# Attention output turned by DMA transposes and multiplied in three fp16 products; row maxima as pairs of 64-row products

## What was changed

Three things are changed together. The maxima are made from high terms alone: each product contracts 64 rows, and products go in pairs of equal size, one from rows of the own half and one from rows of the other half of the core's 128 (a second copy of Q's high terms, QD, lies there), into two PSUM banks; a pair waits until both maxima of the pair before it are reduced. The result y is split by DVE into fp16 high and low parts, each half of a pair of heads is turned by two DMA transposes on the SP queue, and ACT's copy and TensorE's transposes are gone. The output product is three fp16 products for each 128 rows, with w_out scaled and split at the start; the scale is taken back when the output is added to X.

```diff
-MAXES = [(i, k0, min((i + 1) * P - k0, 512)) for i in range(QT) for k0 in range(0, (i + 1) * P, 512)]
+MAXES = [(0, 0, 128), (4, 512, 128), (1, 0, 256), (5, 512, 256), (2, 0, 384), (6, 512, 384),
+         (3, 0, 512), (4, 0, 512), (5, 0, 512), (6, 0, 512), (7, 0, 512), (7, 512, 512)]
+assert sorted(MAXES) == [(i, k0, min((i + 1) * P - k0, 512)) for i in range(QT) for k0 in range(0, (i + 1) * P, 512)]
 assert len(MAXES) == NC
-MAX_AT = [2, 2, 1, 2, 1, 2, 1, 1, 0, 0, 0, 0]
+MAX_AT = [2, 2, 0, 2, 0, 2, 2, 2, 0, 0, 0, 0]
...
+        QD = [sb(f"QD{g}", [P, T], FP16) for g in range(2)]
...
-        ypT = sb("ypT", [P, 2, 512])
+        yh = sb("yh", [P, 2, 4, P], FP16)
+        yl = sb("yl", [P, 2, 4, P], FP16)
+        yhT = sb("yhT", [P, 2, 4, P], FP16)
+        ylT = sb("ylT", [P, 2, 4, P], FP16)
...
+                sp.wait_ge(high_done, 4 * n + 2)
+                for s in range(2):
+                    own, other = halves_of(s)
+                    sp.dma_start(QD[g][other, :], QH[own, :]).then_inc(qk_stack[s], 16)
...
+            def turn_y(n, half):
+
+                wait(sp, o_ps, 2 * n + half - 1)
+                sp.nop(nofuse=True)
+                sp.wait_ge(y_done, 4 * n + 3 + half)
+                sp.nop(nofuse=True)
+                for dst, src in ((yhT, yh), (ylT, yl)):
+                    sp.dma_start_transpose(dst[:, half, :, :], src[:, half, :, :].rearrange("p i d -> p (i d)")).then_inc(yT_done[half], 16)
+
+            def pair(n, g, more, first=False):
+
+                if not first:
+                    turn_y(n - 1, 1)
                 build_qk(n + 1, 1 - g)
                 if more:
                     load_weights(n + 2)
-                for s in range(2):
-                    build_qm(n + 1, s)
+                build_qm(n + 1, 0)
+                turn_y(n, 0)
+                build_qm(n + 1, 1)
...
-            pool.tensor_scalar(wo[:, :, :], wo[:, :, :], vunscale[:, 0:1], None, ALU.mult).then_inc(wo_scaled, 1)
+            pool.tensor_scalar(wo[:, :, :], wo[:, :, :], woscale[:, 0:1], None, ALU.mult).then_inc(wo_scaled, 1)
+            pool.wait_ge(wo_scaled, 1)
+            pool.tensor_copy(wo_h[:, :, :], wo[:, :, :]).then_inc(wo_scaled, 1)
+            pool.wait_ge(wo_scaled, 2)
+            pool.tensor_tensor(wo_l[:, :, :], wo[:, :, :], wo_h[:, :, :], ALU.subtract).then_inc(wo_scaled, 1)
...
-                if not first and t == COPY_Y_AT:
-                    copy_yT(act, n - 1, s)
...
-        def copy_yT(act, n, half):
-
-            act.wait_ge(yT_ps, 2 * n + half + 1)
-            act.activation(ypT[:, half, :], ps_yT, ACT.Copy).then_inc(yT_done, 1)
...
-            elif part == 1:
-                wait(pe, yT_done, 2 * n - 3)
...
-        def max_chunk(pe, n, g, s, t):
-            i, k0, cols = MAXES[t]
+        def max_pair(pe, n, g, s, t):
+
             k = NC * (2 * n + s) + t
+            own, other = (slice(0, HS), slice(HS, P)) if s == 0 else (slice(HS, P), slice(0, HS))
             if t == 0:
-                pe.wait_ge(qk_stack[s], 64 * n + 64)
-            wait(pe, mx_done, k - 1)
-            pe.matmul(ps_mx[t % 2][:, 0:cols], QQ[g][s][:, i * P:(i + 1) * P], KK[g][s][:, k0:k0 + cols],
-                      start=True, stop=True).then_inc(mx_ps, 1)
+                pe.wait_ge(qk_stack[s], 80 * n + 80)
+            wait(pe, mx_done, k)
+            for u, (operand, rows) in enumerate(((QQ[g][s], own), (QD[g], other))):
+                i, k0, cols = MAXES[t + u]
+                pe.matmul(ps_mx[u][:, 0:cols], operand[rows, i * P:(i + 1) * P], KK[g][s][rows, k0:k0 + cols],
+                          start=True, stop=True).then_inc(mx_ps, 1)
...
-        def turn_y(pe, n, half):
-            pe.wait_ge(y_done, 4 * n + 3 + half)
-            if half == 1:
-                pe.wait_ge(low_done, min(4 * n + 12, 4 * NB) if isinstance(n, int) else 4 * n + 12)
-                pe.wait_ge(yT_done, 2 * n + 1)
-            else:
-                pe.wait_ge(low_done, min(4 * n + 8, 4 * NB) if isinstance(n, int) else 4 * n + 8)
-            for i in range(4):
-                last = pe.transpose(ps_yT[:, i * P:(i + 1) * P], yp[:, 4 * half + i, :], c["ident"][:, :])
-            last.then_inc(yT_ps, 1)
...
-            pe.wait_ge(yT_done, 2 * n + half + 1)
-
+            pe.wait_ge(yT_done[half], 32 * n + 32)
             pe.wait_ge(low_done, min(4 * n + 12, 4 * NB) if static else 4 * n + 12)
             if static or half == 1:
                 wait(pe, o_done, 2 * n + half)
             hp = n % NP
-            wof = wo[:, :, :].rearrange("p h d -> p (h d)")
+            wof_h = wo_h[:, :, :].rearrange("p h d -> p (h d)")
+            wof_l = wo_l[:, :, :].rearrange("p h d -> p (h d)")
             for i in range(4):
-                last = pe.matmul(ps_pr[:, i * P:(i + 1) * P], ypT[:, half, i * P:(i + 1) * P],
-                                 wof[:, bass.ts(hp, D)], start=True, stop=True)
+                out = ps_pr[:, i * P:(i + 1) * P]
+                pe.matmul(out, yhT[:, half, i, :], wof_h[:, bass.ts(hp, D)], start=True, stop=False)
+                pe.matmul(out, yhT[:, half, i, :], wof_l[:, bass.ts(hp, D)], start=False, stop=False)
+                last = pe.matmul(out, ylT[:, half, i, :], wof_h[:, bass.ts(hp, D)], start=False, stop=True)
...
-                    for _ in range(MAX_AT[t]):
-                        max_chunk(pe, nn, ng, ns, mt)
-                        mt += 1
+                    if MAX_AT[t]:
+                        max_pair(pe, nn, ng, ns, mt)
+                        mt += MAX_AT[t]
...
-            values(pe, NB - 1, 1, NC - 4)
-            turn_y(pe, NB - 1, 0)
-            values(pe, NB - 1, 1, NC - 3)
+            for t in range(NC - 4, NC):
+                values(pe, NB - 1, 1, t)
             out_product(pe, NB - 1, 0)
-            values(pe, NB - 1, 1, NC - 2)
-            values(pe, NB - 1, 1, NC - 1)
-            turn_y(pe, NB - 1, 1)
...
+            dve.tensor_tensor(yp[:, 4 * Q:4 * Q + 4, own], pv[:, :, 0:HS],
+                              rden[:, Q, :].unsqueeze(2).to_broadcast([P, 4, HS]), ALU.mult).then_inc(y_full, 1)
+            dve.wait_ge(y_full, 2 * h + Q + 1)
             if s == 0:
-                wait(dve, yT_ps, 2 * n - 1 + Q)
-            dve.tensor_tensor(yp[:, 4 * Q:4 * Q + 4, s * HS:(s + 1) * HS], pv[:, :, 0:HS],
-                              rden[:, Q, :].unsqueeze(2).to_broadcast([P, 4, HS]), ALU.mult).then_inc(y_done, 1)
+                wait(dve, yT_done[Q], 32 * n)
+            dve.tensor_copy(yh[:, Q, :, own], yp[:, 4 * Q:4 * Q + 4, own]).then_inc(yh_done, 1)
+            dve.wait_ge(yh_done, 2 * h + Q + 1)
+            dve.tensor_tensor(yl[:, Q, :, own], yp[:, 4 * Q:4 * Q + 4, own], yh[:, Q, :, own],
+                              ALU.subtract).then_inc(y_done, 1)
...
-            dve.tensor_tensor(Xf[:, bass.ds(at, 512)], ps_pr[:, :], Xf[:, bass.ds(at, 512)], ALU.add).then_inc(o_done, 1)
+            dve.scalar_tensor_tensor(out=Xf[:, bass.ds(at, 512)], in0=ps_pr[:, :], scalar=ounscale[:, 0:1],
+                                     in1=Xf[:, bass.ds(at, 512)], op0=ALU.mult, op1=ALU.add).then_inc(o_done, 1)
...
+            link(dve.tensor_reduce(wmax[:, 3:4], wk[:, :], AX.X, ALU.max, apply_absolute_value=True))
+            dve.tensor_reduce(wmax[:, 4:5], wo[:, :, :].rearrange("p h d -> p (h d)"), AX.X, ALU.max,
+                              apply_absolute_value=True).then_inc(wmax_done, 1)
```

More of the change, by code:

```diff
@@ L816 @@
 QKMAX = 2.0 ** 10
+WOMAX = 2.0 ** 10
 SHIFT_UNIT = 2.0 ** 12
@@ L845, in attention_phase @@
         wo = sb("wo", [P, NP, D])
+        wo_h = sb("wo_h", [P, NP, D], FP16)
+        wo_l = sb("wo_l", [P, NP, D], FP16)
         wqk = sb("wqk", [P, 2, P])
@@ L849, in attention_phase @@
         V = sb("V", [P, NB * 2 * QT * VC], FP16)
-        wmax = sb("wmax", [P, 4])
-        wmax_all = sb("wmax_all", [P, 4])
+        wmax = sb("wmax", [P, 5])
+        wmax_all = sb("wmax_all", [P, 5])
+        wobound = sb("wobound", [P, 1])
+        woscale = sb("woscale", [P, 1])
+        ounscale = sb("ounscale", [P, 1])
         qkbound = sb("qkbound", [P, 2])
@@ L905, in attention_phase @@
         ps_shift = ps_mx[1][0:2 * QT, 0:P]
-        ps_yT = banks[7][:, :]
-        ps_proj = (ps_pr[:, :], ps_yT)
+        ps_proj = (ps_pr[:, :], banks[7][:, :])
         w_in = sem("w_in")
@@ L954, in attention_phase @@
         y_done = sem("y_done")
-        yT_ps = sem("yT_ps")
-        yT_done = sem("yT_done")
+        y_full = sem("y_full")
+        yh_done = sem("yh_done")
+        yT_done = [sem("yT_done_a"), sem("yT_done_b")]
         o_ps = sem("o_ps")
@@ L963, in attention_phase @@
         PROJECT_AT = [3, 4, 5, 6]
-        COPY_Y_AT = 2
         OUT_AT = [8, 10]
@@ L1021, in build_qm @@
                     sp.dma_start(dst, src[own, :]).then_inc(qm_stack[s], 16)
-            def pair(n, g, more):
+            def turn_y(n, half):
[8 more added lines that the diff above has]
+                    turn_y(n - 1, 1)
```

(34 more changed lines are left out.)

## What the kernel has to compute

```python
x = x + 0.5 * ffn(layernorm(x))
x = x + attn(layernorm(x))
x = x + 0.5 * ffn(layernorm(x))

def attn(x, w_kv_down, w_kv_up, w_q, w_out):
    kv = (x @ w_kv_down) @ w_kv_up
    k, v = kv[..., :1024], kv[..., 1024:]          # 16 heads of 64
    q = x @ w_q
    att = einsum('bqhd,bkhd->bhqk', q, k) * 64 ** -0.5
    att = softmax(where(causal, att, -inf))
    y = einsum('bhqk,bkhd->bqhd', att, v)
    return y.reshape(B, T, 1024) @ w_out
```

## Where the time went without the edit

| | |
|---|---|
| time, median of three runs | 928.24 us |
| profiled execution, its own time / its span | 929.13 us / 927.4 us |
| busy in the span: PE, DVE, ACT, POOL | 767.2, 657.6, 679.3, 563.3 us |
| attention slots | about 256 to 736 us of the span |
| granted clock of TensorE, 300 to 700 us | 1.00 |
| DMA share, 460 to 540 us | 0.22 of 16 engines |
| start to start of two 512-column fp16 products in a row | about 0.22 us (501.63 to 501.86) |
| one reduction of 128x512 maxima on DVE (L1373) | 684 ns |

### Its profile

How to read it: one execution, slowest core, us unless ns; L and a number is a source line. 1 busy time by engine, 2 the same in 40 slices (tenths; PEclk the granted TensorE clock), 3 DMA queues, 4 the chain that set the end, 5 groups by cost and what they waited for, 6 DMA issues and landing times. The chain is left out here.

```text
span 927.4 us, 25839 instructions
## 1 busy us (share of the span) xinstructions
PE 767.2 (83%) x7194; PEld 555.4 (60%) x7225; DVE 657.6 (71%) x2001; ACT 679.3 (73%) x1501; POOL 563.3 (61%) x670
## 2 busy tenths in 40 slices
PE   4889999107888999999999999999999776999980
PEld 4757777105555665666666666666566565667760
DVE  3858888456967777777777777777767257788873
ACT  2356777215789999999999999999999633767761
POOL 4357775221057786768676876778678625577741
PEclk9999999758989999999999999999999955999995
DMA  9111111342022132212231223213220080111115
GB/s 277 45 30 46 45 48 42 105 122 59 16 64 56 34 75 62 71 31 57 62 74 34 51 62 74 55 30 74 62 68 12 1 262 26 35 47 44 48 34 143
DMA packets 50368, 59.84 MB, mean 65 GB/s; under 512 B 8512, under 2 KB 30288, under 8 KB 50320
## 3 DMA queue, kind: packets, MB, share of 16 engines
q1 hardware_dynamic: 45328, 49.03, 20.7%
q0 software_dynamic: 4992, 10.23, 4.1%
HBM read 25.22 MB, written 8.26 MB: 36 GB/s over the span
## 5 line engine op out<-in xcount | busy, mean ns | idle before, releaser
L1061 POOL TENSOR_TENSOR at_Pl<-at_Pf,at_Ph 128x512 f16<-128x512 f32 (+3 forms) x384 | 345.3, 916 | 123.2 <-ACT at_Ph L1110 120.6
L1103 ACT ACTIVATE at_Pf<-at_bank,lnscale,at_unscale 128x512 f32<-128x512 f32 (+3 forms) x384 | 260.3, 678 | 35.3 <-PE at_bank L1226 20.9
L1110 ACT ACTIVATE at_Ph<-at_Pf 128x512 f16<-128x512 f32 (+3 forms) x384 | 199.3, 529 | 0.0
L1241 PE MATMUL at_bank<-at_V,at_Ph 128*128 (+1 forms) x1152 | 149.0, 193 | 12.6 <-POOL at_Pl L1061 10.2
L1369 DVE CUSTOM_DVE_ANT_0 at_mx_masked<-at_bank,maskrow 128x128 bf16<-128x128 f32 (+3 forms) x256 | 121.9, 486 | 49.2 <-PE at_bank L1203 47.9
L1243 PE MATMUL at_bank<-at_V,at_Ph 128*128 (+1 forms) x1152 | 145.7, 194 | 0.0
L1245 PE MATMUL at_bank<-at_V,at_Pl 128*128 (+1 forms) x1152 | 144.7, 195 | 0.0
L1218 PE MATMUL at_bank<-at_QQ,at_KK 128*128 128x512 f16 (+3 forms) x384 | 126.6, 330 | 14.8 <-ACT at_Pf L1103 14.3
L1241 PEld LDWEIGHTS at_bank<-at_V,at_Ph 128*128 128x128 f16 x1152 | 108.5, 98 | 49.4 <-POOL at_Pl L1061 25.3
L1222 PE MATMUL at_bank<-at_QM,at_KM 128*128 128x512 f16 (+3 forms) x384 | 125.5, 327 | 0.9 <-DVE at_QM L1403 0.9
L1243 PEld LDWEIGHTS at_bank<-at_V,at_Ph 128*128 128x128 f16 x1152 | 107.7, 97 | 17.0
(11 more groups left out here) (240 smaller groups left out, 1586.3 us busy)
## 6 DMA issues: line engine op xcount, KB each, us to landing
at_KK<-at_KH SPq DMA_DIRECT2D x64, 128.0 KB, 2.4
f_W<-in_L_ffn_W_dram SPq DMA_DIRECT2D x2, 2048.0 KB, 15.1
f_Yk<-y_rows SPq DMA_DIRECT2D x8, 512.0 KB, 6.1
at_QQ<-at_QH SPq DMA_DIRECT2D x32, 128.0 KB, 2.3
at_QQ<-at_QL SPq DMA_DIRECT2D x32, 128.0 KB, 2.4
at_QM<-at_QH SPq DMA_DIRECT2D x32, 128.0 KB, 2.2
at_KM<-at_KL SPq DMA_DIRECT2D x32, 128.0 KB, 2.4
xn_rows<-f_xn SPq DMA_DIRECT2D x4, 512.0 KB, 10.4
```

What stands on the lines that cost most here:

```text
L1061: pool.tensor_tensor(Pl[:, t % RP, 0:cols], Pf[:, t % RF, 0:cols], Ph[:, t % RP, 0:cols], ALU.subtract).then_inc(pl_done, 1)
L1103: act.activation(Pf[:, t % RF, 0:cols], ps_st[t % 2][:, o:o + cols], ACT.Exp, bias=c["lnscale"][:, 0:1], scale=unscale[:, 0:1]).then_inc(e ...
L1110: act.activation(Ph[:, (t - 1) % RP, 0:cols], Pf[:, (t - 1) % RF, 0:cols], ACT.Copy).then_inc(ph_done, 1)
L1241: pe.matmul(out, Ph[:, t % RP, b:b + P], V[:, bass.ds(at + HS, HS + 1)], start=first, stop=False, skip_group_check=True)
```

## Timing with the edit

The edit cost 12.5% of the run time.

The kernel became slower: 1044.26 us, median of four runs (1043.07 to 1046.76), against 928.44 us (four runs, 927.75 to 928.91) before. The ratio is 1.1252, interval 1.1229 to 1.1274. The profiled execution has a span of 1044.9 us, 117.5 us more than before; my prediction was 910 us.

What follows compares the result with a forecast made beforehand. ACT was taken to bound the attention stage, coupled with PE and DVE. Slots of 14.25 instead of 15.0 us save 24 us, end and set-up add 5: 928 - 24 + 5 = 909, predicted as 910, 8 in 10 between 896 and 927.

Steps and rivals of the forecast that it cites:

- PE and ACT bounded the stage before: Attention stage: ACT, busy 74.44 of 80 us, bounds it; PE is at 74.56, DVE at 59.32, all three coupled by waits.
- ACT's copy and the fp32 transposes go: Attention slot: ACT loses a 585 ns copy, worth some 0.5 us; PE loses four fp32 transposes, 0.66 us.
- twelve fp16 products are cheap: Output product on PE: twelve short fp16 products, estimated at 0.7 us, replace half of eight fp32 products taking 1.91 us together.
- DVE gains a copy and a subtraction for each output half, estimated at 0.3 us each: DVE's output step in attention: two added instructions per half, 1.3 us more per slot, to 12.4 us.
- where DVE would be the limit: Attention slot: waiting for both reductions of the last pair of maxima makes DVE next limit between fourth and eighth chunk.
- the case that DVE holds back TensorE: Attention stage: DVE delays PE and through it ACT, 0.4 us more per slot, about 945 us; slower had chance 0.14.
- if the two 64-row halves run side by side, 1 us more goes: Maxima on PE: running paired 64-row products together saves 1 us more per slot.
- The 4608 columns at 0.22 us per 512: Maxima on PE: the columns covered per slot, put near 1.9 us.
- the transfers have most of a slot of slack: DMA transfers in attention: they stay off the path, except at the end.
- The end and the set-up: Outside the slots: turning the last half by DMA adds about 4 us, the larger set-up 1 us more.

## Afterwards

### Why the prediction was wrong

I predicted 910 us; the time rose from 928.4 to 1044.3 us.

**The main cause.** DVE's output step (divide by the row sum, then split into fp16 high and low parts) went from 0.66 to 2.41 us on average, two times in each of 32 slots (a slot is the work on one head), and DVE does it ahead of the reductions, the additions and the shift that TensorE waits for. Half of the loss is the stretching of two of its instructions beside POOL: the fp32-to-fp16 cast took 293 ns at best and 825 ns on average, the subtraction 424 and 896 ns. With both parts made straight from PSUM, in more instructions but none of them stretched, the step took 1.56 us and the kernel 987.6 us: 57 us of 116 back. TensorE's waits for the addition and the shift behind the step fell from 44.7 to 8.3 us in 400. That POOL does the stretching is shown by position alone: all 186 stretched casts and subtractions of four kernels started while an instruction of POOL was under way and ended 0.15 or 0.28 us after it, and the 84 with no POOL instruction beside them were never stretched.

The rest is told by the parts done alone: the DMA turn with the split alone took 958.2 us (30 us more than before), with a step of 1.62 us in which only the cast is stretched, and less; the paired maxima alone took 947.2 us (19 us more). So 67 of the 116 us come only when both are there. With the split from PSUM, and so without the stretching, both together still lost 59 us, 10 more than the 49 of the two alone, though the turn alone has part of the stretching too. What these 10 us and more are no run took apart.

**What held.** That PE and ACT bounded the stage before, and are coupled to DVE. That ACT's copy and the fp32 transposes go, and that twelve fp16 products are cheap: in the changed kernel they took from 510.53 to 511.20 us, 0.67 us, against 0.7 expected. That the two 64-row products run side by side. Little of it could show, for neither PE nor ACT is the limit any more: ACT was busy 57.7 of 80 us instead of 74.4.

**The step that failed first: "DVE gains a copy and a subtraction for each output half, estimated at 0.3 us each".** I took the length from the multiply beside it, which reads PSUM and took 424 ns in every trace. The two new instructions read fp32 in SBUF while POOL, busy 58 of 80 us before and 48 after, did the same. In the changed kernel a cast beside POOL took 1.28 us and one with POOL idle 0.29 us. I had 1.3 us more per slot (four times 0.3 is 1.2); it was 2 x (2.41 - 0.66) = 3.5 us. A step with nothing stretched took 1.42 us, which makes 1.5 us per slot: the estimate was near for that case, and what it left out is the stretching.

**The second: where DVE would be the limit.** I named the stretch between the fourth and eighth of a slot's twelve chunks. Time was lost there (2.0 us per pair of heads, at chunks 6 and 7, counted from 0, of the second slot), but more at the ends of slots, where I had not looked: DVE does the output step of 3.2 to 3.4 us and behind it the addition and the shift. TensorE waited 2.4 us at the second output product, for the addition, and 1.9 us at the second score product of a slot, for the shift. For the case that DVE holds back TensorE I had foreseen 945 us: that named the mechanism, with 0.4 us per slot where 3.7 were lost, and I gave a slower kernel only 0.14.

**The third: "if the two 64-row halves run side by side, 1 us more goes".** They do, but a pair of 512 columns costs 0.41 us with the changes into and out of it, against 0.42 us for two products of 128 rows. The gain is nil, smaller pairs cost more than two single products (together an estimated 8 us of the 19), and the wait for both reductions is new. With the pairs put two chunks apart, and nothing else of the change, the kernel took 947.7 us against 947.2 with them close, though TensorE's wait for the reductions fell from 30.0 to 13.3 us in 400: their place is not what costs. What the rest of the 19 us is stays open. (The 4608 columns at 0.22 us per 512 are also 1.98 us, not 1.9.)

**The fourth: "the transfers have most of a slot of slack".** Landing took 2.4 to 2.5 us, hardly more than the 2.2 to 2.3 of the plain copies, but each transpose holds the queue for 1.2 us at its issue, and two stand ahead of the stacks of the next pair. With the turn alone, TensorE waited 13 times, 10.1 us in 400, for those stacks. With the split from PSUM it was 13.2 us. In the changed kernel the later shift hides it (0.6 us).

**Left out: the clock.** After an idle stretch of 2.4 us TensorE ran at 1.2 GHz for at least 2.5 us, where the kernel before held 2.4 GHz all the time from 300 to 700 us; the mean granted clock there is 0.91 in the changed kernel and 0.95 with the split from PSUM. The products behind such a stall are slower too. This is part of the 116 us and may be part of the 57, and is not measured apart.

**The end and the set-up** were sized well enough in sum, 5.5 us against 5, with the single terms off both ways. The prediction gave no working for them. From the last reciprocal to the last addition 7.5 us now pass (850.33 to 857.83) instead of 4.7 (736.06 to 740.72), 2.8 us against 4 predicted; the first high part of exp (ACT's copy) comes at 260.5 instead of 257.8 us, 2.7 against 1.

### What to carry to other kernels

Price an instruction of DVE with its operands' places and with what POOL does at that moment: here the ones that read PSUM kept their length, and the cast of fp32 in SBUF took up to four times its shortest. Before work is put on an engine that is not full, see what stands behind it in that engine's fixed order and who waits for that. And count the way in and out of products that share the array: one pair at a time between full products gained nothing here. Whether several pairs in a row gain was not tried.

### What the runs showed of the hardware that was not expected

- The same cast 128x256 took 293 to 1296 ns and the same subtraction 424 to 1407 ns, by where they fell beside POOL's instructions (1.16 us for 128x512): stretched, they ended 0.15 and 0.28 us after the instruction of POOL under way at their start; a multiply of that size from PSUM took 423 to 426 ns in all runs.
- A pair of 64-row products starts within 10 ns, but costs about 0.1 us going in and 0.1 us coming out, so that one pair of 512 columns (0.41 us) is no faster than two full products (0.42 us).
- A DMA transpose of a 128x512 fp16 tile landed after 2.4 to 2.5 us and held the SP queue for 1.2 us, twice what a plain copy of 128 KB held (0.6 us).
